# GELU as one ScalarE function, and the FFN of six batches taken in pairs

## The edit

GELU becomes one ScalarE instruction that reads `fc1`'s PSUM bank and writes `hidT`. The steps `u`, `u_sq`, `u_in`, `tanh` and `hid` are gone, and so is the halved gate. Batches (0, 1), (2, 3) and (4, 5) go through the FFN as one group of 256 columns, 6 and 7 singly. All four lists are laid out anew. On ScalarE the first eight GELUs stand together between `exp:16` and `exp:17`, the next eight stand in twos between the later pairs of `exp`, and the rest follow the last `exp`.

```diff
-GT = 4
+GROUPS = ((0, 1), (2, 3), (4, 5), (6,), (7,))
+GROUP_OF = {b: (g, j) for g, bs in enumerate(GROUPS) for j, b in enumerate(bs)}
+GW = 2 * S
...
     "ACT": """
...
+        modulate1:7 v_hi:6 exp:14 read_k:4 p_hi:14 read_o:2 exp:15 modulate2:1 p_hi:15 square:7 exp:16 gelu:0
+        gelu:1 p_hi:16 v_hi:7 gelu:2 gelu:3 hi_q:6 gelu:4 hi_k:6 gelu:5 gelu:6 hi_q:7 gelu:7 exp:17 exp:18
+        p_hi:17 read_o:3 p_hi:18 read_q:6 read_x1:2 hi_k:7 read_x1:3 read_k:5 exp:19 p_hi:19 exp:20 modulate2:2
+        exp:21 p_hi:20 read_q:7 p_hi:21 read_o:4 read_k:6 modulate2:3 exp:22 exp:23 p_hi:22 read_k:7 p_hi:23
+        gelu:8 gelu:9 read_x1:4 exp:24 exp:25 p_hi:24 read_o:5 p_hi:25 gelu:10 gelu:11 exp:26 exp:27 modulate2:4
+        p_hi:26 p_hi:27 gelu:12 gelu:13 read_x1:5 exp:28 exp:29 p_hi:28 p_hi:29 read_o:6 gelu:14 gelu:15 exp:30
+        exp:31 modulate2:5 p_hi:30 p_hi:31 read_x1:6 gelu:16 gelu:17 gelu:18 gelu:19 modulate2:6 read_o:7
+        gelu:20 gelu:21 read_x1:7 gelu:22 gelu:23 gelu:24 gelu:25 modulate2:7 gelu:26 gelu:27 gelu:28 gelu:29
+        gelu:30 gelu:31 gelu:32 gelu:33 gelu:34 gelu:35 gelu:36 gelu:37 gelu:38 gelu:39""",
...
-                elif step == "u_sq":
-
-                    n = i
-                    pool.wait_ge(u_done, GT * n + GT)
-                    if n >= 2:
-                        pool.wait_ge(in_done, n - 1)
-                    nc.gpsimd.tensor_tensor(u_sq[:, n % 2], u[:, n % 4], u[:, n % 4], ALU.mult).then_inc(sq2_done, 1)
...
+                elif step == "gelu":
+
+                    g, m = divmod(i, KH)
+                    n = S * len(GROUPS[g])
+                    act.wait_ge(fc1_ps, i + 1)
+                    if g >= 2:
+                        act.wait_ge(fc2_ps, g - 1)
+                    nc.scalar.activation(hidT[:, g % 2, m, 0:n], ps_f1[m % 2][:, 0:n], ACT.Gelu_apprx_tanh,
+                                         bias=bfc1[:, m:m + 1]).then_inc(hid_done, 1)
...
-                        dve.wait_ge(fc2_ps, b - 1)
-                    nc.vector.scalar_tensor_tensor(out=hidT[:, b % 2, GT * g:GT * (g + 1)], in0=u_th[:, n % 2], scalar=1.0,
-                                                   in1=u[:, n % 4], op0=ALU.add, op1=ALU.mult).then_inc(hid_done, 1)
...
+                    pe.wait_ge(h2_done, GROUPS[g][-1] + 1)
...
+                    take("f1b" if m % 2 else "f1a", hid_done, i + 1)
                     for k in range(KC):
...
+                        last = nc.tensor.matmul(ps_f1[m % 2][:, 0:n], wfc1[:, k, m * P:(m + 1) * P],
+                                                h2T[:, g % 2, k, 0:n], start=(k == 0), stop=(k == KC - 1))
...
+                    pe.wait_ge(hid_done, i + 1)
...
                     for c in range(KC):
...
+                        last = nc.tensor.matmul(ps_f2[:, c * GW:c * GW + n], wfc2[:, m, c * P:(c + 1) * P],
+                                                hidT[:, g % 2, m, 0:n], start=(m == 0 and c == 0), stop=(m == KH - 1),
```

More of the change, by code:

```diff
@@ L50 @@
 NEWTON = 3
-GELU_IN = float(np.sqrt(2.0 / np.pi).astype(np.float32))
-GELU_CUBE = 0.044715
 SMALL = {}
@@ L78 @@
     "PE": """
[L79 to L102, removed]
-    "ACT": """
[L104 to L119, removed]
@@ L120 @@
-    "DVE": """
[L121 to L134, removed]
@@ L135 @@
-    "POOL": """
[L136 to L141, removed]
+        ada:0 ada:1 flip_x:0 qk:0 flip_x:1 qk:1 v:0 flip_x:2 qk:2 v:1 flip_q:0 v:2 flip_k:0 flip_x:3 scores:0
@@ new lines @@
+        scores:1 qk:3 v:3 flip_p:0 flip_p:1 flip_q:1 values:0 scores:2 scores:3 values:1 flip_k:1 flip_p:2
+        flip_p:3 scores:4 flip_q:2 scores:5 values:2 values:3 flip_q:3 flip_p:4 flip_p:5 flip_k:2 flip_o:0
+        scores:6 values:4 scores:7 values:5 proj:0 flip_x:4 flip_k:3 flip_p:6 flip_p:7 flip_x1:0 scores:8
+        values:6 scores:9 values:7 flip_x:5 qk:4 flip_p:8 v:4 flip_p:9 qk:5 scores:10 values:8 flip_x:6
+        scores:11 values:9 flip_h2:0 flip_p:10 flip_o:1 flip_p:11 qk:6 values:10 scores:12 proj:1 v:5 flip_p:12
@@ new lines @@
+        scores:13 flip_x1:1 flip_q:4 values:11 v:6 flip_p:13 flip_q:5 flip_x:7 scores:14 values:12 flip_k:4
+        flip_o:2 scores:15 values:13 flip_p:14 qk:7 flip_h2:1 flip_p:15 scores:16 fc1:0 fc1:1 v:7 scores:17
+        flip_p:16 values:14 values:15 fc1:2 fc1:3 fc1:4 fc1:5 fc1:6 fc1:7 scores:18 fc2:0 fc2:1 proj:2 flip_p:17
+        flip_p:18 flip_o:3 values:16 flip_q:6 flip_x1:2 values:17 proj:3 scores:19 flip_k:5 values:18 flip_x1:3
+        fc2:2 fc2:3 scores:20 fc2:4 flip_p:19 fc2:5 fc2:6 scores:21 flip_h2:2 fc2:7 values:19 flip_p:20 flip_q:7
@@ new lines @@
+        flip_p:21 flip_o:4 scores:22 values:20 flip_k:6 flip_h2:3 scores:23 proj:4 values:21 flip_k:7 flip_p:22
+        fc1:8 flip_p:23 fc1:9 scores:24 values:22 scores:25 flip_x1:4 values:23 fc2:8 fc2:9 fc1:10 flip_p:24
+        flip_o:5 flip_p:25 fc1:11 scores:26 values:24 scores:27 values:25 fc2:10 fc2:11 proj:5 flip_h2:4
+        flip_p:26 flip_p:27 fc1:12 fc1:13 scores:28 scores:29 values:26 flip_x1:5 fc2:12 fc2:13 fc1:14 fc1:15
+        values:27 flip_p:28 flip_p:29 flip_o:6 scores:30 values:28 scores:31 values:29 fc2:14 fc2:15 proj:6
@@ new lines @@
+        flip_h2:5 flip_p:30 flip_p:31 flip_x1:6 fc1:16 fc1:17 values:30 values:31 fc2:16 fc2:17 fc1:18 fc1:19
+        flip_h2:6 fc2:18 fc2:19 flip_o:7 fc1:20 fc1:21 proj:7 fc2:20 flip_x1:7 fc2:21 fc1:22 fc1:23 fc2:22
+        fc2:23 fc1:24 fc1:25 flip_h2:7 fc1:26 fc1:27 fc2:24 fc1:28 fc2:25 fc2:26 fc2:27 fc1:29 fc1:30 fc2:28
+        fc1:31 fc1:32 fc2:29 fc1:33 fc1:34 fc2:30 fc1:35 fc1:36 fc2:31 fc1:37 fc1:38 fc2:32 fc2:33 fc1:39 fc2:34
+        fc2:35 fc2:36 fc2:37 fc2:38 fc2:39""",
+    "ACT": """
+        modulate1:0 modulate1:1 square:0 square:1 v_hi:0 modulate1:2 hi_q:0 hi_k:0 square:2 v_hi:1 read_q:0
+        read_k:0 v_hi:2 modulate1:3 exp:0 exp:1 square:3 hi_q:1 p_hi:0 p_hi:1 hi_k:1 read_q:1 read_k:1 exp:2
+        exp:3 p_hi:2 hi_q:2 p_hi:3 hi_q:3 hi_k:2 hi_k:3 read_q:2 exp:4 exp:5 read_q:3 p_hi:4 p_hi:5 v_hi:3
+        read_k:2 read_o:0 exp:6 exp:7 modulate1:4 p_hi:6 p_hi:7 read_x1:0 read_k:3 exp:8 modulate1:5 exp:9
+        p_hi:8 square:4 p_hi:9 v_hi:4 modulate1:6 exp:10 modulate2:0 exp:11 p_hi:10 square:5 hi_k:4 p_hi:11
+        hi_q:4 read_o:1 exp:12 v_hi:5 p_hi:12 square:6 read_x1:1 hi_q:5 exp:13 read_q:4 p_hi:13 hi_k:5 read_q:5
+        modulate1:7 v_hi:6 exp:14 read_k:4 p_hi:14 read_o:2 exp:15 modulate2:1 p_hi:15 square:7 exp:16 gelu:0
[7 more added lines that the diff above has]
+        gelu:30 gelu:31 gelu:32 gelu:33 gelu:34 gelu:35 gelu:36 gelu:37 gelu:38 gelu:39""",
@@ new lines @@
+    "DVE": """
+        stats1:0 stats1:1 ada:0 stats1:2 stats1:3 ada:1 read_qk:0 sums:0 read_qk:1 read_v:0 sums:1 unit:0
+        read_qk:2 lo_q:0 read_v:1 lo_k:0 sums:2 read_v:2 max:0 max:1 read_qk:3 unit:1 sums:3 lo_q:1 p_lo:0
+        p_lo:1 lo_k:1 max:2 max:3 o:0 unit:2 unit:3 p_lo:2 lo_q:2 p_lo:3 lo_q:3 max:4 max:5 lo_k:2 lo_k:3 o:1
+        read_v:3 p_lo:4 p_lo:5 max:6 max:7 x1:0 o:2 p_lo:6 p_lo:7 max:8 stats2:0 max:9 read_qk:4 o:3 read_v:4
+        p_lo:8 sums:4 p_lo:9 norm2:0 max:10 max:11 o:4 read_qk:5 unit:4 p_lo:10 sums:5 lo_k:4 lo_q:4 max:12 x1:1
+        p_lo:11 read_v:5 read_qk:6 unit:5 max:13 stats2:1 lo_q:5 read_v:6 p_lo:12 o:5 max:14 p_lo:13 norm2:1
+        lo_k:5 max:15 o:6 p_lo:14 sums:6 read_qk:7 max:16 p_lo:15 sums:7 read_v:7 max:17 o:7 p_lo:16 unit:6
+        lo_q:6 unit:7 lo_k:6 lo_q:7 max:18 x1:2 p_lo:17 p_lo:18 o:8 x1:3 max:19 stats2:2 stats2:3 max:20 lo_k:7
+        p_lo:19 norm2:2 max:21 out:0 o:9 p_lo:20 norm2:3 out:1 p_lo:21 max:22 max:23 x1:4 o:10 p_lo:22 p_lo:23
+        max:24 max:25 o:11 stats2:4 p_lo:24 p_lo:25 max:26 max:27 o:12 norm2:4 x1:5 p_lo:26 p_lo:27 max:28
+        max:29 stats2:5 o:13 p_lo:28 p_lo:29 max:30 max:31 o:14 norm2:5 out:2 out:3 x1:6 p_lo:30 p_lo:31
+        stats2:6 o:15 norm2:6 x1:7 stats2:7 norm2:7 out:4 out:5 out:6 out:7""",
@@ L142 @@
+    "POOL": """
+        stats1:0 stats1:1 stats1:2 norm1:0 norm1:1 norm1:2 stats1:3 qk_norm:0 norm1:3 norm1:4 v_parts:0
+        qk_norm:1 qk_norm:2 qk_norm:3 norm1:5 v_parts:1 v_parts:2 xg1:0 xg1:1 v_parts:3 xg2:0 xg1:2 xg1:3
+        norm1:6 norm1:7 xg1:4 rstd2:0 qk_norm:4 v_parts:4 qk_norm:5 xg2:1 v_parts:5 rstd2:1 v_parts:6 xg1:5
+        qk_norm:6 qk_norm:7 v_parts:7 xg1:6 xg1:7 xg2:2 xg2:3 rstd2:2 rstd2:3 xg2:4 rstd2:4 xg2:5 rstd2:5 xg2:6
+        rstd2:6 xg2:7 rstd2:7""",
 }
@@ L227, in block_kernel @@
         x1n = sb("x1n", [P, 2, C])
[L228 to L231, removed]
-        u_th = sb("u_th", [P, 2, GT, S])
-        hidT = sb("hidT", [P, 2, KH, S])
-        g2h = sb("g2h", [P, KC, B])
+        h2T = sb("h2T", [P, 2, KC, GW])
+        hidT = sb("hidT", [P, 2, KH, GW])
         outT = sb("outT", [P, 2, KC, S])
@@ L292, in block_kernel @@
         fc1_ps = sem("fc1_ps")
-        u_done = sem("u_done")
-        sq2_done = sem("sq2_done")
-        in_done = sem("in_done")
-        tanh_done = sem("tanh_done")
         hid_done = sem("hid_done")
@@ L495, in _ @@
```

(86 more changed lines are left out.)

## The computation

```python
def _gelu_tanh(u):
    c = np.sqrt(2.0 / np.pi).astype(np.float32)
    return 0.5 * u * (1.0 + jnp.tanh(c * (u + 0.044715 * u ** 3)))
ada = (jax.nn.silu(cond_BD) @ Wada.T + bada).reshape(Bs, 1, 6, Cx)
...
def attn(xin):
    ...
    qn = q / jnp.maximum(jnp.linalg.norm(q, axis=-1, keepdims=True), 1e-12) * sm
    kn = k / jnp.maximum(jnp.linalg.norm(k, axis=-1, keepdims=True), 1e-12)
    scores = jnp.einsum('bhqd,bhkd->bhqk', qn, kn) + attn_bias
    p = jax.nn.softmax(scores, axis=-1)
    o = jnp.einsum('bhqk,bhkd->bhqd', p, v)
    ...
    return o @ Wproj.T + bproj
x = x + attn(_ln(x) * (scale1 + 1.0) + shift1) * gamma1
h = _gelu_tanh((_ln(x) * (scale2 + 1.0) + shift2) @ Wfc1.T + bfc1)
x = x + (h @ Wfc2.T + bfc2) * gamma2
```

## Baseline

| what | value |
|---|---|
| time, median of 3 | 198.56 us |
| profiled execution: time, span | 198.46 us, 196.7 us |
| PE busy | 164.2 us (83%) |
| DVE busy | 148.4 us (75%) |
| ACT busy | 128.6 us (65%) |
| POOL busy | 125.1 us (64%) |
| mean granted clock of TensorE | 0.957 |

### One profiled run, no edit

How to read it: one execution, slowest core, us unless ns; L and a number is a source line. 1 busy time by engine, 2 the same in 40 slices (tenths; PEclk the granted TensorE clock), 3 DMA queues, 4 the chain that set the end, 5 groups by cost and what they waited for, 6 DMA issues and landing times.

```text
span 196.7 us, 4478 instructions
## 1 busy us (share of the span) xinstructions
PE 164.2 (83%) x1392; PEld 135.5 (69%) x1392; DVE 148.4 (75%) x550; ACT 128.6 (65%) x339; POOL 125.1 (64%) x285
## 2 busy tenths in 40 slices
PE   0349876677588898898999999999999999899983
PEld 0349533435457554686779887889799989798982
DVE  1370136847979899999999999999899988855531
ACT  3000124766778887999499788999589689366610
POOL 1267937988885787799997785489802624756210
PEclk9999999957955999999999999999999999999999
DMA  6999200000000000000000010000000000000000
GB/s 128 375 431 415 123 0 2 2 3 0 0 2 0 3 2 0 3 2 3 2 0 5 0 30 0 0 5 28 3 27 0 3 27 3 3 27 3 27 27 27
DMA packets 3926, 8.56 MB, mean 44 GB/s; under 512 B 320, under 2 KB 2368, under 8 KB 3392
## 3 DMA queue, kind: packets, MB, share of 16 engines
q1 hardware_dynamic: 3904, 8.29, 11.8%
HBM read 7.24 MB, written 1.05 MB: 42 GB/s over the span
## 4 chain that ended last, share of the span: by engine, by line
PE 38%; DVE 18%; ACT 13%; POOL 11%; issue 10%; DMA 5%; SPq 2%; DVEq 0%; ACTq 0%; POOLq 0%
PE ps_f L826 8%; ACT e L467 6%; DMA wada<-w_ada_dram 5%; PE ps_qk L725 5%; PE ps_u L696 4%; PE ps_f1a L710 4%; DVE ps_u L621 3%; PE ps_u L756 3%; PE ps_f1a L814 3%; PE ps_qk L696 2%; PE ps_f1b L814 2%; POOL ln_t L353 2%; PE ps_f1a L791 2%; PE ps_misc L696 2%; DVE pT_lo L627 2%
## 5 line engine op out<-in xcount | busy, mean ns | idle before, releaser
L467 ACT ACTIVATE e<-ps_u,nmax 128x128 f32<-128x128 f32 x128 | 36.5, 390 | 10.5 <-DVE nmax L621 10.4
L826 PE MATMUL ps_f<-hidT,wfc 128*128 128x128 f32 x256 | 35.0, 278 | 0.8 <-DVE outT L537 0.8
L621 DVE CUSTOM_DVE_ANT_0 ps_u<-ps_u,sm 128x128 f32<-128x128 f32 x128 | 32.9, 320 | 2.5 <-PE ps_u L756 2.5
L826 PEld LDWEIGHTS ps_f<-hidT,wfc 128*128 128x128 f32 x256 | 31.3, 192 | 1.6 <-issue 1.0
L411 POOL TENSOR_TENSOR u_sq<-u 128x512 f32<-128x512 f32 x16 | 17.1, 1066 | 21.8 <-ACT u L509 21.8
L696 PE MATMUL ps_u<-sm,e 128*128 128x128 f32 x128 | 21.9, 299 | 5.6 <-ACT e L467 5.2
L627 DVE TENSOR_TENSOR pT_lo<-ps_u,pT_hi 128x512 f16<-128x512 f32 x32 | 21.7, 683 | 2.6 <-ACT pT_hi L480 2.3
L696 PEld LDWEIGHTS ps_u<-sm,e 128*128 128x128 f32 x128 | 15.4, 151 | 9.5 <-ACT e L467 8.5
L725 PE MATMUL ps_qk<-wqkv,h1T 128*128 128x512 f32 x32 | 19.1, 728 | 2.6 <-ACT h1T L428 1.8
L480 ACT CAST pT_hi<-ps_u 128x512 f16<-128x512 f32 x32 | 19.8, 621 | 2.1 <-PE ps_u L696 1.9
L428 ACT ACTIVATE h1T<-ps_misc,ada 128x128 f32<-128x128 f32 x16 | 6.7, 490 | 21.7 <-PE ps_misc L696 21.5
(11 more groups left out here) (93 smaller groups left out, 391.1 us busy)
## 6 DMA issues: line engine op xcount, KB each, us to landing
wfc<-w_fc_dram SPq DMA_DIRECT2D x2, 1024.0 KB, 14.9
xn<-x_tok_dram SPq DMA_DIRECT2D x4, 256.0 KB, 8.1
wada<-w_ada_dram SPq DMA_DIRECT2D x1, 1024.0 KB, 10.2
xT<-x_T_dram SPq DMA_DIRECT2D x1, 1024.0 KB, 12.0
out_dram<-outT SPq DMA_DIRECT2D x8, 128.0 KB, 2.2
wqkv<-w_qkv_dram SPq DMA_DIRECT2D x1, 768.0 KB, 7.8
wada<-w_ada_dram SPq DMA_DIRECT2D x1, 512.0 KB, 6.4
sm<-small_dram SPq DMA_DIRECT2D x1, 412.0 KB, 3.3
```

What stands on the lines that cost most here:

```text
L467: last = nc.scalar.activation(e[:, i % 2, h], ps_u[i % 2][:, h * S:(h + 1) * S], ACT.Exp, scale=-1.0, bias=nmax[:, i % 2, h:h + 1])
L621: last = nc.vector.tensor_tensor_reduce(out=sc, in0=sc, in1=mask, scale=-1.0, scalar=F32_MAX, op0=ALU.add, op1=ALU.min, accum_out=nmax[:, ...
L826: last = nc.tensor.matmul(ps_f2[:, c * S:(c + 1) * S], wfc2[:, m, c * P:(c + 1) * P], hidT[:, b % 2, m], start=(m == 0 and c == 0), stop=( ...
```

## A guess before measuring

It took the kernel as bound partly by TensorE, otherwise by a mix of the other engines. About 2 us for squarings and some 10 us for other relief, less 4 us back, gave 8 us net: 190.5 us, range 182 to 199.

## Measured

The edit cost 0.75% of the run time.

The kernel took 200.28 us, the median of ten runs (199.17 to 203.08), against 198.66 us before (198.11 to 199.59). The ratio is 1.0075, 95% interval 1.004 to 1.011: slower by 0.75%, 1.5 us, where 8 us less had been forecast. The profiled execution took 201.44 us with a span of 199.4 us, 1.2 us above the median; its granted clock was 0.949 over the span, against 0.957 in the profiled execution before, and 1.00 (2.4 GHz) in both from 100 us on.

A forecast was written before the change was run, and what follows sets the result against it.

The forecast's parts named there:

- two squarings on the chain: On GpSimd, among the small steps of the second layer norm: two squarings of about 1.0 us each, about 2 us off.
- the other GELU links: On the chain: with shorter VectorE and GpSimd queues and better filled TensorE, some 10 us off.
- the 12 us for the removed work and what it would free: Chain time off: about 2 us for two squarings, some 10 us for other GELU links, shorter queues and better filled TensorE.
- The load term: On ScalarE: 11 table changes, 14 us; some between exp pairs, giving 4 us back together with FFN work pushed late.
- its own sum of near 125 us: ScalarE: loses 25.7 us bias adds and 10.1 us tanh, gains 18 us GELUs and 14 us loads; stays near 125 us.
- The strongest opposite case of the prediction: Loop from exp to values: all 14 us of loads fall there, removed work mostly off path; near 203 us, slower chance 0.15.
- Pairs pushed work behind the attention: Behind the last attention unit: pairs push more FFN work there, part of the 4 us back shared with table loads.

## Afterwards

### Why the prediction was wrong

The forecast was 190.5 us, made of 12 us off (2 for two squarings on the chain, 10 for the other GELU links, shorter queues and a better filled TensorE) and 4 us back (table loads between exps, FFN work pushed to the end). The kernel became 1.5 us slower: 200.28 against 198.66 us, ratio 1.0075 (1.004 to 1.011).

**The cause in one line.** The change takes about 43 us of work from VectorE and GpSimd that was worth 1.1 us of time, its new order with pairs brings some 2.5 us more, and its eleven ScalarE table loads cost about 5 us (3.5 to 6.7), more than both. Only the passes replaced by one ScalarE instruction, in the old order and with a function that needs no load: ratio 0.9944 to the kernel before. The whole change with tanh in the place of GELU, the same instructions but no table loads: 0.982, so pairs and order are worth 1 - 0.982/0.9944 = 1.2% (the intervals leave 0.4 to 2.1%), and the loads the step from 0.982 to 1.0075, 2.6%. The 2.5 us are what is left between two kernels, not a price taken by itself, and part of them may be TensorE's clock: the runs compared were granted 0.974 to 0.982 with the pairs and 0.956 to 0.963 in the old order.

**The step that failed is the 12 us for the removed work and what it would free.** The prediction read two squarings of 1.0 us on the chain of waits and took it that their time, and 10 us more in the other GELU links, in shorter queues and in a better filled TensorE, would come off. Measured, the removed work brought 1.1 us, and with the pairs and the new order, the work that they defer included, 3.6 us. Being on the chain showed only which path ended last, not by how much. With the passes away, TensorE's share of the chain rose from 38 to 61% and VectorE's and GpSimd's fell from 29 to 9%, but the kernel gained 1.1 us. Nor was TensorE the one limit behind them: with half of fc1's matmuls left out, 14.3 us of TensorE by the length of its records, the kernel before gained 1.9 us, and the one without the passes 2.7 us. So several paths seem to be nearly level, and neither relief alone brought much; which path holds the time when both are gone wasn't tested.

**The load term was somewhat too small.** The prediction gave 4 us for loads and deferred work together; the loads alone cost about 5 us of their 14.1. The clock is not behind that: at the same granted clock, 0.98, a run with the loads took 199.17 us and two without them 194.66 and 194.79 us, 4.4 us less. The prediction counted the loads rightly, eleven of 1.283 us, and rightly left ScalarE's sum about where it was (130.3 us after, 128.6 before); its own sum of near 125 us came out 5 us low, since it took off the rows of the bias adds whole, though rows of neighbours overlap by about 0.1 us. But the sum over the span hides that ten of the eleven fall between 111 and 167 us, eight of them in four turns of the late attention. There ScalarE was busy 19.47 of 20 us, against 16.11 before. Without loads a turn of two attention units took 6.4 us instead of 7.4. That its two loads, 2.57 us, cost only 1.0 us fits TensorE, which rose from 17.91 to 19.30 of 20 us and then set the pace. The eight loads of these turns, replaced alone, account for 3.6 us. As a check from the other side, 17 such loads put into the kernel before, with nothing else moved, cost 13.6 us of their 21.8. The strongest opposite case of the prediction, all loads on the loop and 203 us, had the mechanism right (the loads on the loop, the removed work mostly off the path) and its size too large.

**Pairs pushed work behind the attention, as the prediction had said, and in the traces by about as much as they and the new order freed.** Of two kernels with neither passes nor loads, the one in the old order ended its last exp at 164.8 us with 30.4 us behind it, the one with pairs and the new order at 159.2 us with 36.1 us behind it. Their profiled executions end level, at 195.2 and 195.3 us; the 2.5 us above are from all their runs. The work that waits shows in the traces: before, 44 FFN records, 4.9 us of TensorE, were done by 100 us, while after the first one starts at 100.2 us, since a pair waits for both its layer norms. Behind the last exp the FFN has about 7 us more of TensorE's time than before. This is read from the traces. A kernel with pairs only from the second batch on, which would price it alone, wasn't tried, nor was the new order without pairs.

### What to carry to other kernels

A link on the chain of waits says which path ended last, not what its removal is worth: where several engines are busy for most of the span (here 64 to 83%) and their lists are fixed, take one suspected cost away by itself and look at the time, before counting it as gain. When ScalarE alternates between functions of different tables, count the loads in the stretch where they fall, against what that stretch leaves free, and not against the engine's sum over the span. Larger groups of work start later: ask which idle time the early pieces had been filling.

### What the runs showed of the hardware

A change of tables costs its 1.283 us and the overlap of its neighbours: in the rows of ScalarE the load starts 0.01 to 0.02 us after the instruction in front of it ends, and the next one follows 0.01 to 0.02 us after it, where two GELUs in a row overlap by 0.1 us (the second starts at 144.50 us, the first ends at 144.60). Copies and casts between exp and GELU bring no load of their own, and tanh and exp need none between them: the kernel with tanh in the place of GELU has a single load, the first.

GELU from PSUM with a bias costs what the plain bias add did: 0.37 us for 128 columns in the undisturbed rows of the tail, as the bias add of 128 columns, and 0.47 us for 256. Doubling the columns cost 27% more time.
